# Bias sums kept on chip, and keys turned from the chunk's record, in the scan of a TTT layer

### What does this kernel compute?

```python
def step(carry, inp):
    W1c, b1c = carry
    xq, xk, xv, et = inp
    Z1 = xk @ W1c + b1c
    grad = _ln_l2_bwd(Z1, xv - xk, g, bb)
    Attn1 = jnp.tril(xq @ xk.swapaxes(-1, -2))
    b1_bar = b1c - jnp.tril(et) @ grad
    Z1_bar = xq @ W1c - et * Attn1 @ grad + b1_bar
    last_eta = et[..., -1, :, None]
    W1n = W1c - (last_eta * xk).swapaxes(-1, -2) @ grad
    b1n = b1c - (last_eta * grad).sum(-2, keepdims=True)
    return ((W1n, b1n), xq + _ln(Z1_bar, g, bb, EPS_IN))
```

### What does the change do?

The bias sum at the start of each tile row is copied by ScalarE into `b_snap`, spread over the head pairs with zeros elsewhere, and the read-out's bias matmul takes it from there; the store to HBM and the load back are gone. The second load of the keys is gone: TensorE turns the columns of keys of each record (four transposes for each chunk instead of four for each tile), and ScalarE copies the result in one copy over 128 partitions, instead of two over 64 for each tile. The wait for `grad_in` moves from the bias matmul to the weighted matmul.

```diff
-        k_t = [[sb(f"k_t{q}{b}", [P, HP, P, 2]) for b in range(B)] for q in range(2)]
+        k_t = [sb(f"k_t{q}", [P, B, HP, 2 * P]) for q in range(2)]
+        b_snap = many("sum_snap", [P, PB, HP, HD], 2)
+        of_n = sb("of_n", [P, 2])
...
-                            sp.dma_start(s_snap[bass.ds(v * 2 + p, 1), g].rearrange("o p b e -> (o p) (b e)"),
-                                         b_sum[g][0][:].rearrange("p b e -> p (b e)")).then_inc(snap_gone[g].sem, 16)
...
-                            sp.dma_start(b_sb[q][64 * n:64 * n + CS], s_snap[bass.ds(sc, 1), g, :, b % PB].rearrange(
-                                "o (a t n) e -> n (o t) a e", n=2, t=CS)[n]).then_inc(grad_in[q].sem, 16)
...
-                    b, n = (c // 2 + 1) % B, p + 1 + (c // 2 + 1) // B
-                    sp.wait_ge(turn_k.sem, turn_k.at(v * 8 + at.slot + 1 + B, 0))
-                    load_keys(k_in[:], k_loaded, b, v * 2 + n)
...
+            def keep_sum(g, at):
+
+                act.wait_ge(b_sum_sb[g].sem, b_sum_sb[g].at(at.s - at.c, 0))
+                for a_ in range(HP):
+                    rows = slice(32 * a_, 32 * a_ + 32)
+                    a.copy(b_snap[g][at.p][rows, :, a_], b_sum[g][0][rows]).then_inc(sum_kept[g].sem, 1)
...
-            def keys_out(count, q, b):
-
-                act.wait_ge(turn_k.sem, turn_k.at(count, 1))
-                for n in range(2):
-                    rows = slice(64 * n, 64 * n + 64)
-                    a.copy(k_t[q][b][rows, :, :, n], ps_turn[rows]).then_inc(k_t_sb.sem, 1)
+            def keys_out(at):
+
+                act.wait_ge(turn_k.sem, turn_k.at(at.s, 1))
+                a.copy(k_t[at.p][:, :, :, 2 * CS * at.c:2 * CS * at.c + 2 * CS].rearrange("p b a n -> p (b a) n"),
+                       ps_turn[:].rearrange("p b (a n) -> p (b a) n", a=HP)).then_inc(k_t_sb.sem, 1)
...
+                if scan and at.c in (1, 2):
+                    keep_sum(at.c % GR, at)
                 if at.odd:
                     if kq:
                         query_turned(kq)
                 elif proj:
                     normed(proj)
+                if scan and not at.odd:
+                    keys_out(after(at))
...
-                    state_out(0, following)
+                    state_out(0, after(at))
+                if scan and at.odd:
+                    keys_out(after(at))
...
+            def turn_keys(at):
+
+                pe.wait_ge(rec_in[at.ring].sem, rec_in[at.ring].at(at.round, 16))
+                pe.wait_ge(k_t_sb.sem, k_t_sb.at(at.s, 0))
+                for b in range(B):
+                    done = pe.transpose(ps_turn[:, b], record[at.ring][:, b, 0:2 * HD], T.ident[:])
                 done.then_inc(turn_k.sem, 1)
...
+                pe.wait_ge(k_t_sb.sem, k_t_sb.at(s, 1))
                 pe.wait_ge(state_sb[g].sem, state_sb[g].at(s, 1))
...
+                for n in range(2):
+                    pe.matmul(ps_out[n][:, :, 0:HD], of_n[:, n:n + 1].broadcast_to([P, P]), b_snap[g][par][:, b % PB],
+                              start=True, stop=False, skip_group_check=True)
...
                 elif gone:
                     tile_project(gone, 3)
+                if scan and not at.odd:
+                    turn_keys(after(at))
                 if scan:
                     project_k(1, at)
...
                 if at.odd:
+                    if scan:
+                        turn_keys(after(at))
                     if proj:
                         tile_project(proj, 2)
-                    if scan:
-                        if kq:
-                            pe.wait_ge(q_t_sb.sem, q_t_sb.at(kq[0], 1))
-                        turn_keys(at.v * 8 + at.slot + B, k_in, at.v * 8 + at.slot, k_loaded)
```

More of the change, by code:

```diff
@@ L1503, in _, with scan_and_read @@
             loop(pe, body)
-def scan_and_read(nc, T, d, x_in, rec, q_in, grad, s_snap, x_out, chan_stats):
+def scan_and_read(nc, T, d, x_in, rec, q_in, grad, x_out, chan_stats):
     GR = 2
@@ L1576, in scan_and_read @@
         mb0 = sb("mb0", [NH, 1])
-        k_in = sb("k_in", [P, NH, HD])
         q_sb = [sb(f"q_in{q}", [P, B, NH, HD]) for q in range(2)]
         grad_sb = [sb(f"grad_in{q}", [P, NH, HD]) for q in range(2)]
-        b_sb = [sb(f"b_in{q}", [P, HP, HD]) for q in range(2)]
         x_sb = [sb(f"x_in{q}", [P, UNITS, P]) for q in range(2)]
@@ L1609, in scan_and_read @@
         read_eps = sb("read_eps", [P, 2])
-        ones = sb("ones", [P, P])
         ps_w = ps("ps_w", [P, 2, GR, PB, 2, HD])
@@ L1626, in scan_and_read @@
         grad_gone = [[one(f"grad_gone{g}{q}", 16) for q in range(2)] for g in range(GR)]
-        snap_gone = sig("snap_gone", 16)
         z_ps = sig("z_ps")
@@ L1644, in scan_and_read @@
         kept_sb = one("kept_sb")
-        k_loaded = one("k_loaded", 32)
-        first_keys = [one(f"first_keys{b}", 32) for b in range(B)]
+        sum_kept = sig("sum_kept", HP)
         q_loaded = [one(f"q_loaded{q}", 16) for q in range(2)]
-        grad_in = [one(f"grad_loaded{q}", 64) for q in range(2)]
+        grad_in = [one(f"grad_loaded{q}", 32) for q in range(2)]
         x_loaded = [one(f"x_loaded{q}", 16) for q in range(2)]
@@ L1655, in scan_and_read @@
         turn_k = one("turn_k")
-        k_t_sb = one("k_t_sb", 2)
+        k_t_sb = one("k_t_sb")
         turn_o = one("turn_o")
@@ L1712, in loop, with after @@
                     body(Place(SC // 2, p, c), False)
+        def after(at):
+            return Place(at.v, at.p, at.c + 1) if at.c < 7 else Place(at.v + at.p, 1 - at.p, 0)
         def state_of(g, at):
@@ L1722, in load_record @@
                              ).then_inc(rec_in[ring].sem, 16)
-            def load_keys(dst, landed, b, sc):
-                for n in range(2):
[L1726 to L1732, removed]
             for s in range(2):
                 load_record(s, s)
-            load_keys(k_in[:], k_loaded, 0, 1)
             sp.wait_ge(state_sb[0].sem, state_sb[0].at(0, 1))
@@ L1741, in body @@
                 if scan:
-                    if c == 0:
-                        for g in range(GR):
-                            sp.wait_ge(b_sum_sb[g].sem, b_sum_sb[g].at(s, 0))
-                            sp.dma_start(s_snap[bass.ds(v * 2 + p, 1), g].rearrange("o p b e -> (o p) (b e)"),
-                                         b_sum[g][0][:].rearrange("p b e -> p (b e)")).then_inc(snap_gone[g].sem, 16)
                     for g in range(GR):
@@ L1772, in body @@
                             sp.wait_ge(grad_gone[g][k].sem, grad_gone[g][k].at(sc * 4 + 4, 0))
-                        sp.wait_ge(snap_gone[g].sem, snap_gone[g].at(sc + 1, 0))
                         for n in range(2):
@@ L1776, in body @@
                                          grad[:, bass.ds(sc * P, P), n, b].rearrange("a t e -> t a e")).then_inc(grad_in[q].sem, 16)
-                        for n in range(2):
-                            sp.dma_start(b_sb[q][64 * n:64 * n + CS], s_snap[bass.ds(sc, 1), g, :, b % PB].rearrange(
-                                "o (a t n) e -> n (o t) a e", n=2, t=CS)[n]).then_inc(grad_in[q].sem, 16)
[L1780 to L1788, removed]
-                    b, n = (c // 2 + 1) % B, p + 1 + (c // 2 + 1) // B
-                    sp.wait_ge(turn_k.sem, turn_k.at(v * 8 + at.slot + 1 + B, 0))
-                    load_keys(k_in[:], k_loaded, b, v * 2 + n)
+                elif scan and c == 3:
+                    if not isinstance(v, int):
+                        sp.wait_ge(qb_sb.sem, qb_sb.at(v * 8 + p * 4 - 4, 0))
+                    sp.dma_start(q_sb[p][:].rearrange("p b h e -> p b (h e)"), q_in[:, bass.ds((v * 2 + p) * P, P)].rearrange("b n c -> n b c")
+                                 ).then_inc(q_loaded[p].sem, 16)
             loop(sp, body)
@@ L1797, in _ @@
             for g in range(GR):
-                sp.wait_ge(snap_gone[g].sem, snap_gone[g].at(SC, 0))
                 for q in range(2):
                     sp.wait_ge(grad_gone[g][q].sem, grad_gone[g][q].at(SC * 4, 0))
-            sp.wait_ge(k_loaded.sem, k_loaded.at(TILES + 1, 0))
             for q in range(2):
@@ L1825, in gradients @@
                 pool.wait_ge(b_step_sb[g].sem, b_step_sb[g].at(s, 1))
-                if c % RING == RING - 1:
-                    pool.wait_ge(snap_gone[g].sem, snap_gone[g].at(at.v * 2 + at.p + 1, 0))
+                if c == RING - 1:
+                    pool.wait_ge(sum_kept[g].sem, sum_kept[g].at(at.v * 2 + at.p, HP))
                 pool.wait_ge(z_ps[g].sem, z_ps[g].at(s, 0))
@@ L1905, in _ @@
             act_steps.then(act, a.activation(spare[:], eps[:], ACT.Sqrt))
-            for b in range(B):
-                keys_out(b, 0, b)
+            keys_out(Place(0, 0, 0))
             state_out(0, Place(0, 0, 0))
@@ L1971, in body @@
                 kq, out, norm, proj, gone = (at.tile(n) for n in (KQ, OUT, NORM, PROJ, LEAVE))
-                following = Place(at.v, at.p, at.c + 1) if at.c < 7 else Place(at.v + at.p, 1 - at.p, 0)
                 if scan:
```

(46 more changed lines are left out.)

### What does the profiler show before the change?

The page is one execution under the profiler, slowest core; times in us unless marked ns, Lnnn a source line. Parts: engine busy times, 40 slices in busy tenths (PEclk is TensorE's granted clock), DMA queues, the critical chain, the costliest instruction groups (busy, mean ns, idle before and its releaser), DMA issues. The chain is left out here.

```text
span 6034.6 us, 139327 instructions
## 1 busy us (share of the span) xinstructions
PE 5435.4 (90%) x42562; PEld 3858.9 (64%) x42562; DVE 3921.2 (65%) x14040; ACT 2358.1 (39%) x6645; POOL 2375.7 (39%) x3910
## 2 busy tenths in 40 slices
PE   5999999999688888898888888897899999599999
PEld 2444444444377777777777777777666666377777
DVE  5666666656677777777777777776566666444444
ACT  0111111111255555555555555554333333233333
POOL 1444444444355555555555555553112222122221
PEclk8999999999788988989889999998999999799999
DMA  4444444343345544545455455453212211122221
GB/s 176 159 142 143 138 155 144 120 130 124 105 118 124 126 121 124 125 123 125 122 125 127 120 127 127 126 127 93 113 77 90 89 62 61 66 91 90 90 90 72
DMA packets 771865, 694.46 MB, mean 115 GB/s; under 512 B 334160, under 2 KB 672472, under 8 KB 760184
## 3 DMA queue, kind: packets, MB, share of 16 engines
q1 hardware_dynamic: 613160, 541.06, 31.2%
q10 hardware_dynamic: 157904, 144.22, 7.1%
HBM read 402.96 MB, written 282.20 MB: 114 GB/s over the span
## 5 line engine op out<-in xcount | busy, mean ns | idle before, releaser
L1496 PE MATMUL proj_ps<-proj_w_sb,proj_h 128*128 128x512 f32 x3072 | 1351.1, 598 | 0.0
L1496 PEld LDWEIGHTS proj_ps<-proj_w_sb,proj_h 128*128 128x128 f32 x3072 | 580.4, 192 | 746.6 <-issue 727.4
L2287 PE MATMUL scan_ps_y<-scan_o_t,proj_wo_sb 128*128 128x128 f32 x4096 | 614.0, 296 | 2.1 <-ACT scan_o_t L1920 2.1
L1399 DVE SCALAR_TENSOR_TENSOR proj_lin<-proj_ps,proj_rstd,proj_wbias_sb 128x512 f32<-128x512 f32 x384 | 283.8, 747 | 500.9 <-PE proj_ps L1496 495.1
L1823 POOL TENSOR_TENSOR scan_b_step<-scan_core,scan_rate_last 128x128 f32<-128x128 f32 x512 | 321.9, 629 | 617.1 <-DVE scan_core L2076 616.8
L2287 PEld LDWEIGHTS scan_ps_y<-scan_o_t,proj_wo_sb 128*128 128x128 f32 x4096 | 532.2, 203 | 47.8 <-ACT scan_o_t L1920 2.6
L1884 ACT ACTIVATE scan_square<-scan_ps_z 128x64 f32<-128x64 f32 x1024 | 217.9, 219 | 719.4 <-PE scan_ps_z L2205 700.1
L1877 ACT COPY scan_state_w<-scan_ps_w 128x512 f32<-128x512 f32 x480 | 280.8, 585 | 328.1 <-PE scan_ps_w L2217 323.4
L2217 PE MATMUL scan_ps_w<-scan_step,scan_record 64*128 64x128 f32 x4088 | 383.1, 310 | 24.5 <-DVE scan_step L2081 23.6
L1308 POOL TENSOR_TENSOR proj_by_cos<-proj_lin,proj_rope 128x512 f32<-128x512 f32 x256 | 333.2, 1315 | 167.9 <-DVE proj_lin L1399 126.0
L2055 DVE TENSOR_TENSOR scan_zg<-scan_ps_z,scan_gain 128x128 f32<-128x128 f32 x512 | 145.9, 285 | 386.2 <-ACT scan_square L1884 326.0
(11 more groups left out here) (317 smaller groups left out, 12143.3 us busy)
## 6 DMA issues: line engine op xcount, KB each, us to landing
scan_record<-records SPq DMA_DIRECT2D x258, 392.0 KB
records<-proj_rec ACTq DMA_DIRECT2D x256, 392.0 KB, 3.6
spectra<-fourier_spec SPq DMA_DIRECT2D x16, 2112.0 KB, 6.5
fourier_spec<-spectra SPq DMA_DIRECT2D x16, 2112.0 KB, 8.2
scan_k_in<-records SPq DMA_DIRECT2D x258, 128.0 KB, 5.3
proj_h<-x SPq DMA_DIRECT2D x32, 1024.0 KB, 6.6
queries<-proj_q ACTq DMA_DIRECT2D x128, 256.0 KB, 3.7
gradients<-scan_stored SPq DMA_DIRECT2D x512, 64.0 KB
```

Source lines behind the costliest of these rows:

```text
L1399: v.scalar_tensor_tensor(lin[q][:, n], ps[q][n][:], rstd[k][:, j:j + 1], T.wbias[:, n], ALU.mult, ALU.add).then_inc(lin_sb.sem, 1)
L1496: last = pe.matmul(ps[j % 2][n][:], h[k][:, ct, j * P:(j + 1) * P], T.w[:, n, ct], start=ct == 0, stop=ct == CT - 1)
L2287: pe.matmul(ps_y[:, n], T.wo[:, ct, n * P:(n + 1) * P], o_t[:, ct], start=ct == 0, stop=False)
```

### How fast was the old version?

| | value |
|---|---|
| time, median of 3 runs | 6032.22 us (6026.91 to 6053.81) |
| profiled execution: time, span | 6036.71 us, 6034.6 us |
| PE busy | 5435.4 us (90%) |
| DVE busy | 3921.2 us (65%) |
| ACT busy | 2358.1 us (39%) |
| POOL busy | 2375.7 us (39%) |
| window 2700 to 3000 us: PE busy, ACT busy, granted clock, DMA share | 264.73 us, 172.52 us, 0.89, 0.50 |
| window 3000 to 3300 us: the same | 268.77 us, 177.43 us, 0.92, 0.51 |

### What did the forecast say?

It took TensorE and SyncE's queue as nearly full in the joined stage. Waits won, 1.77 us a tile, less 0.61 added, gave 149 us over 128 tiles; less 10, about 140: 5890 us, 8 times in 10 between 5815 and 5965.

### Did it help?

The kernel now needs 2.8% less time.

The changed kernel takes 5870.48 us (median of 4 runs, 5862.97 to 5882.56), the kernel before beside it 6035.81 us: a ratio of 0.9724 (95% interval 0.9696 to 0.9753), 2.8% faster. It lies in the joined stage, whose 128 tiles of work on the scan went from 2539 us (1601 to 4140) to 2376 us (1594 to 3970), 163 us less.

What follows compares the result with a forecast made beforehand.

Steps and rivals of the forecast that it cites:

- SyncE's queue runs nearly full and its lateness reaches the others: Joined stage, 2700 to 3300 us: SyncE's queue waits for a producer only 11.9 of 600 us; TensorE and GpSimd stand for its loads.
- The waits for the two loads, the copied state and the normed output go: TensorE, joined stage: waits of 21.5, 6.6, 16.2 and 8.9 us in 600 us mostly go, 53.2 us, 1.77 us a tile.
- strongest way to a slower kernel: TensorE needs records earlier; if the queue runs late, it waits 1.5 us a tile, about 6160 us; slower by over 0.5%: 0.06.
- TensorE's added work is 0.61 us a tile: TensorE, joined stage: four more key transposes a tile, 18.3 us in the 600 us window, 0.61 us a tile.
- The copies of the bias sum and waits that stay cost 10 us: ScalarE, idle over 40% of the time, takes eight small copies every four tiles; these and remaining waits take 10 us off the gain.

### Why was the prediction right in its time and wrong in its terms?

The forecast was 5890 us (5815 to 5965), the measured time 5870.48 us, a gain of 165 us where some 140 had been summed. The time is near by luck: a cost that the sum left out and a gain that it left out are of the same size.

All percentages here come from ratios to the kernel before on the same chip (6035.81 us beside the changed kernel, 6018.83 or 6007.26 us beside the other runs).

The main cause of the outcome: the loads that went away had stood ahead of each chunk's record in SyncE's fixed program, so records and bias sums came late, TensorE stood for them, and its clock fell to half behind such waits. The stage that the change touches (the joined scan and read-out of the first layer, 128 tiles) took 2539 us before, 22% of it at half clock, and 2376 us after, 8% of it. The number that shows it: with the removed loads and the store issued again and read by nobody, the changed kernel took 6210.92 us, 6.1% more than without them; with the record issued ahead of them, and ahead of the wait for the second group's gradients, the same loads cost 1.0% (5803.27 against 5756.25 us). The kernel before, with that move of the record's load alone, took 5825.57 us, 3.1% less. The larger share belongs to the loads of the bias sums: with that part alone the kernel took 5916.67 us, 1.7% less than before, the 89.7 us of waits for the loaded bias sum were gone, and so were all but 2.5 us of the 179.0 us in which engines stood for records. With the keys part alone (the keys turned from the record, the bias sums stored and loaded as before) it took 6086.47 us, 1.1% more. The keys part pays only beside the other, 0.9724 / 0.9827 = 0.990, 1.0% on top.

Point by point:

- *SyncE's queue runs nearly full and its lateness reaches the others.* The lateness was there; that the amount of issuing caused it was wrong. The queue waited 97.1 of 2539 us for a producer, and with the same transfers in another order 388.2 us while the kernel became 3.1% faster. Its order alone was enough to hold it up.
- *The waits for the two loads, the copied state and the normed output go, 1.77 us a tile, and none comes in their place but for the 10 us below.* The second half of this step failed. The waits did go (89.7, 16.9, 80.0 and 38.7 us in the stage to 0, 0, 5.3 and 0), but idle time fell only from 2.31 to 1.62 us a tile, 0.70 before rounding. The new wait of TensorE for the record (the keys, targets and rate of a chunk, from which it now turns the keys) took back 109.9 us, 0.86 a tile, and a new wait for the turned queries 28.4 us, 0.22 a tile. The forecast had the record's wait only as its strongest way to a slower kernel, with 1.5 us a tile; a little over half of that was real in the changed kernel, and with the loads of the bias sums kept it was 207.0 us and the kernel became slower. The waits behind ScalarE were not worth their length either: with the bias part alone they stayed (89.0 us for the state, 78.8 us for the normed output), and the kernel was still 1.7% faster.
- *TensorE's added work is 0.61 us a tile.* Mis-sized: 1.11 by the busy times of the groups. The transposes themselves cost 0.72, part of it at half clock. The bias matmul was taken as unchanged and went from 0.81 to 1.20, 50 us over 128 tiles.
- *The copies of the bias sum and waits that stay cost 10 us.* Too low. The copies are 294 ns each and now stand ahead of ScalarE's copy of the turned queries: TensorE stands the 28.4 us for that, 31 times. The kernel before did not have this wait, nor did the one with the keys part alone; with the bias part alone it was 27.6 us.
- *Not in the sum at all: the clock.* The forecast counted a wait at its own length. Stretches at half clock went from 22% to 8% of the stage, and TensorE's busy time, with 1.11 us of new work, fell by 0.58 us a tile. The work that did not change took 1.69 us a tile less, 216 us over the stage. The clock accounts for some 180 us of them at most (0.11 of 2539 us less 0.04 of 2376); the rest is not explained.

Idle time, 0.70 less, and busy time, 0.58 less, make 1.27 us a tile before rounding, 163 us. The time came out near because the clock, left out, gave back what the record's wait and the work under-counted had taken.

How much of the 1.7% of the bias part is its own wait (89.7 us) and how much the records' was not measured apart. Nor was the record's place ahead of the loads separated from its place ahead of the wait for the gradients. That the kernel before lost time to the order alone is shown by its run with the record early, where the wait for the bias sum fell to 24.9 us with the load still there.

### What carries over to other kernels?

When one engine issues all transfers in a fixed order, ask of each removed or added transfer what it stands in front of, not only how many bytes it has: with the bias sums' 32 KB a tile (and their store) gone the kernel was 1.7% faster, with the keys' 256 KB a tile gone, but their record needed sooner, 1.1% slower. A load that feeds the recurrence is issued as soon as its buffer is free, ahead of waits for another product and of loads that can come later. Here that move, of one load in each chunk, was worth 3.1% without any other change (5825.57 against 6007.26 us), as much as the whole change under study. A change that makes an engine need data earlier is costed together with the load's place. A wait of TensorE of some 4 us is costed at its length plus the half clock that followed it here.

### What did the runs show of the hardware?

A wait of 4.14 us was followed by some 12 us at half clock, in which 16 matmuls took 3.67 instead of 2.00 us; around the end of a wait of 3.49 us for a record in the changed kernel (3026.02 us), the clock of 3025 to 3030 us was 0.52. After waits of 0.76 and 0.37 us the same groups ran at full clock.

Two matmuls on 64 rows each were not replaced at no cost by two on 128 rows. The bias matmuls of a tile spanned 0.70 us (3007.89 us in the kernel before) and 1.03 us after (3006.42 us), with the same 256 columns and both at full clock:

```profile
3006.42 1.03 PE L2205 MATMUL scan_ps_out<-scan_sum_snap,scan_of_n 128*128 128x256 f32 x4
```

Each group stands as four records. The mean of one fell, from 484 to 428 ns, while the busy time of the group rose: before, the records on rows 0 to 63 and those on rows 64 to 127 ran in pairs, whose starts lie 7 ns apart. The Trainium skill, TensorEngine Tiling (Array Packing), section "Overview", says that matmuls with small dimensions can share the array as independent tiles; the two spans agree.

The time of an issue on SyncE's queue did not go by its bytes. One load of the bias sums (16 KB) took 1154 ns to issue in the median of the kernel before, and up to 4507 ns; one load of a record (392 KB) took 624 ns in the median. The same 16 KB load took 455 ns in the median with the record's load early, and 363 ns both with the keys' second load gone and with all loads issued again in the changed kernel. One load of the gradients (128 KB) took 844 ns before and 389 ns after the change. What lengthens them inside the queue was not tried.
